# Two attention passes of a graph network: the next group's softmax chain is cut into pieces, its turned one-hots move to ScalarE, and the last group's chain stands alone

### What does this kernel compute?

```python
h = (x @ W).reshape(n, HEADS, OUT_DIM)
a_src = jnp.einsum('nhc,hc->nh', h, att_src)
a_dst = jnp.einsum('nhc,hc->nh', h, att_dst)
e = jax.nn.leaky_relu(a_src[src] + a_dst[dst], NEG_SLOPE)
m = jax.ops.segment_max(e, dst, num_segments=n)
e = jnp.exp(e - m[dst])
denom = jax.ops.segment_sum(e, dst, num_segments=n)
alpha = e / (denom[dst] + 1e-16)
out = jax.ops.segment_sum(h[src] * alpha[:, :, None], dst, num_segments=n)
```

### What does the change do?

The turns now pass `after`, the number of groups that are still to come (3 for "three or more"), and the turn before the remainder is unrolled. On VectorE each block of the chain is cut into pieces, one behind each add; a piece begins with `made()`, the wait for what the piece before issued, in place of the waits inside a block. The first two scans move ahead of the adds. With one head, the two batches of one-hots (four at a time by a broadcast compare) become 16 single compares, one behind each add. With eight heads, ScalarE makes the turned one-hots by two activations. For the last group (`after == 1` in group 24) the chain is not between the adds of group 24, but all of it behind them; TensorE's and ScalarE's parts of it move likewise. `SUM_BANKS` holds the same four banks as before.

```diff
+            for b in range(RING):
+                group(TURNS - 1, b, False, min(3, LEFT + RING - 1 - b))
             for b in range(LEFT):
-                group(TURNS, b, False)
+                group(TURNS, b, False, LEFT - 1 - b)
...
+                def target_onehots(g, reused):
+
+                    act.wait_ge(*ph.at("dloc_in", 16 * (g + 1)))
+                    if reused:
+                        act.wait_ge(*ph.at("ad_mm", 2 * g))
+                    nc.scalar.activation(onehot_T, dloc_T, ACT.Abs, bias=iota_col[:, 0:1], scale=-1.0).then_inc(ph("far"), 1)
+                    act.wait_ge(*ph.at("far", g + 1))
+                    nc.scalar.activation(onehot_T, onehot_T, ACT.Relu, bias=ones[:, 0:1], scale=-1.0).then_inc(ph("turned"), 1)
...
                     if heads > 1 and after > 0:
+                        target_onehots(g + 1, True)
                         block_onehots(ROUND * g + ROUND, (2 * b + 2) % RING, not first_group)
...
+                    if heads > 1 and after == 1:
+                        scores_of(g + 1, it + (b + 1) // RING, (b + 1) % RING, True)
...
-                            if k == 4:
+                        if after > 1:
+                            if k == 1:
                                 end_rows(g + 1)
-                            if k in (5, 6):
-                                targets(g + 1, tile_of, k - 5, True)
-                            if k == 7:
+                            if k in (4, 7):
+                                targets(g + 1, tile_of, k // 7, True)
+                            if k == 5:
                                 end_cols(g + 1)
-                            if k == 10:
+                            if k == 9:
                                 maxima(g + 1)
...
+                    if after == 1:
+                        sources(g + 1, it + (b + 1) // RING, (b + 1) % RING, True)
+                        end_rows(g + 1)
+                        for half in range(2):
+                            targets(g + 1, tile_of, half, True)
+                        end_cols(g + 1)
+                        maxima(g + 1)
...
+                def step_onehot(g, b, k, reused):
+
+                    if reused and k % GROUP == 0:
+                        dve.wait_ge(*ph.at("mm", ROUND * g + k - 2 * GROUP))
+                    nc.vector.tensor_scalar(onehot_b[(2 * b + k // GROUP) % RING][:, k % GROUP, :], iota_row[:, :],
+                                            dloc[:, bass.ds(ROUND * g + k, 1)], None, ALU.is_equal).then_inc(ph("onehot"), 1)
+
+                def made():
+                    dve.wait_ge(seq.semaphore, seq.base + seq.n)
...
+                    ratios(g, first_group)
+                    if after > 1:
+                        step_forward(g + 1, True)
+                    rescale(g, regs[0])
+                    if after > 1:
+                        step_backward(g + 1, True)
                     if heads > 1:
                         scale(b, 1)
...
+                        if heads == 1 and after > 0:
+                            step_onehot(g + 1, bn, k, not first_group or k >= GROUP)
+                        if after > 1:
+                            if k == 1:
+                                link_carry()
+                            if k == 2:
+                                link_ends(g + 1)
+                            if k == 3:
+                                link_scans()
+                            if k == 4:
+                                link_out(g + 1, True)
+                            if k == 6:
+                                group_ends(g + 1)
+                            if k == 7:
+                                group_forward(g + 1)
+                            if k == 8:
+                                group_backward(g + 1)
+                            if k == 9:
+                                target_scores(g + 1)
+                            if k == 10:
+                                tops(g + 1, bn, True)
+                            if k == 11:
+                                with_targets()
+                            if k == 12:
+                                sloped()
+                            if k == 13:
+                                exponents(g + 1)
+                            if k == 14:
+                                old_exponent()
...
-                        if after > 0:
-                            if k == 1:
-                                step_maxima(g + 1, True)
-                            if k == 5:
-                                linked_steps(g + 1, True)
-                            if k == 7 and heads == 1:
-                                block_onehots(ROUND * g + ROUND + GROUP, (2 * b + 3) % RING, True)
-                            if k == 8:
-                                group_maxima(g + 1)
-                            if k == 11:
-                                exponents(g + 1, bn, True)
-                            if k == 14:
-                                weights(g + 1, bn, True)
-                                if heads > 1:
-                                    scale(bn, 0)
+                    if after == 1:
+                        link_carry()
+                        step_forward(g + 1, True)
...
+                        old_exponent()
+                    if after > 0:
+                        weights(g + 1, bn, True)
+                        if heads > 1:
+                            scale(bn, 0)
```

More of the change, by code:

```diff
@@ L25 @@
 ROUNDS = STEPS // ROUND
-SUM_BANKS = (0, 1, 2, 3)
+SUM_BANKS = {1: (0, 1, 2, 3), HEADS: (0, 1, 2, 3)}
 RING = 3
@@ L357, in turns @@
             for b in range(RING):
-                group(0, b, b == 0)
-            with loop(1, TURNS) as it:
+                group(0, b, b == 0, 3)
+            with loop(1, TURNS - 1) as it:
                 for b in range(RING):
-                    group(it, b, False)
+                    group(it, b, False, 3)
+            for b in range(RING):
+                group(TURNS - 1, b, False, min(3, LEFT + RING - 1 - b))
             for b in range(LEFT):
-                group(TURNS, b, False)
+                group(TURNS, b, False, LEFT - 1 - b)
         def rounds(engine, body, count):
@@ L821, in attention_phase @@
                 if heads > 1:
+                    target_onehots(0, False)
                     for g in range(2):
@@ L824, in attention_phase, with group @@
                         block_onehots(GROUP * g, g, False)
-                exps(0, 0)
+                exps(0, 0, False)
                 if heads == 1:
                     scales(0, 0)
-                def group(it, b, first_group):
+                def group(it, b, first_group, after):
                     g = RING * it + b
-                    after = 2 if it is not TURNS else LEFT - 1 - b
                     if heads > 1 and after > 0:
+                        target_onehots(g + 1, True)
                         block_onehots(ROUND * g + ROUND, (2 * b + 2) % RING, not first_group)
                         block_onehots(ROUND * g + ROUND + GROUP, (2 * b + 3) % RING, True)
+                    if heads > 1 and after == 1:
+                        scores_of(g + 1, it + (b + 1) // RING, (b + 1) % RING, True)
                     if after > 0:
-                        exps(g + 1, (b + 1) % RING)
+                        exps(g + 1, (b + 1) % RING, True)
                         if heads == 1:
                             scales(g + 1, (b + 1) % RING)
-                    if heads > 1 and after > 1:
+                    if heads > 1 and after > 2:
                         scores_of(g + 2, it + (b + 2) // RING, (b + 2) % RING, not first_group)
@@ L1265, in rescale @@
                     if heads == 1:
-                        pe.wait_ge(*ph.at("onehot", 4 * g + 1))
+                        pe.wait_ge(*ph.at("onehot", ROUND * g + 1))
                     else:
@@ L1280, in attention_phase, with group @@
                 sources(1, 0, 1, True)
-                def group(it, b, first_group):
+                sums = SUM_BANKS[heads]
+                def group(it, b, first_group, after):
                     g = RING * it + b
-                    after = 2 if it is not TURNS else LEFT - 1 - b
                     if after > 0:
@@ L1299, in group @@
                                 pe.wait_ge(*ph.at("scaled", 4 * g + k // 4 + 1))
-                        if not (first_group and k < 4):
-                            pe.wait_ge(*ph.at("added", ROUND * g + k - 3))
-                        nc.tensor.matmul(banks[SUM_BANKS[k % 4]][:, 0:D + w], onehot_b[(2 * b + k // GROUP) % RING][:, k % GROUP, :],
+                        if not (first_group and k < len(sums)):
+                            pe.wait_ge(*ph.at("added", ROUND * g + k - len(sums) + 1))
+                        nc.tensor.matmul(banks[sums[(ROUND * b + k) % len(sums)]][:, 0:D + w],
+                                         onehot_b[(2 * b + k // GROUP) % RING][:, k % GROUP, :],
```

(117 more changed lines are left out.)

13 lines of the change are left out of this document (6 added, 7 removed).

### Where does the old version spend its time?

How to read it: one execution, slowest core, us unless ns; L and a number is a source line. 1 busy time by engine, 2 the same in 40 slices (tenths; PEclk the granted TensorE clock), 3 DMA queues, 4 the chain that set the end, 5 groups by cost and what they waited for, 6 DMA issues and landing times. The chain is left out here.

```text
span 3433.6 us, 57353 instructions
## 1 busy us (share of the span) xinstructions
PE 2542.9 (74%) x11170; PEld 1807.8 (53%) x11171; DVE 2358.7 (69%) x6774; ACT 1238.3 (36%) x2727; POOL 2190.6 (64%) x2233
## 2 busy tenths in 40 slices
PE   4779999964676665688888898888889636666661
PEld 3456666642454443466666676666666424444440
DVE  8766666644666666666666546777774448888888
ACT  2122222212333333566666453333333423333331
POOL 0067777737777774677777407777771367777774
PEclk8789999986877777799999999999999867777776
DMA  3145555544444443688888613333332044444441
GB/s 90 45 142 173 174 171 169 172 100 114 126 125 126 125 125 47 212 263 261 264 261 263 141 47 102 103 102 102 101 102 24 29 120 129 127 127 128 128 89 37
DMA packets 235559, 453.84 MB, mean 132 GB/s; under 512 B 49949, under 2 KB 149685, under 8 KB 235446
## 3 DMA queue, kind: packets, MB, share of 16 engines
q0 software_dynamic: 99840, 274.68, 30.6%
q1 hardware_dynamic: 135606, 178.02, 15.4%
HBM read 380.24 MB, written 72.28 MB: 132 GB/s over the span
## 5 line engine op out<-in xcount | busy, mean ns | idle before, releaser
L1664 DVE TENSOR_TENSOR acc<-acc,psum 128x256 f32 (+2 forms) x2080 | 877.5, 422 | 417.2 <-PE psum L1148 259.8
L1148 PE MATMUL psum<-G,onehot 128*128 128x256 f32 x2496 | 770.0, 404 | 147.4 <-DVE acc L1664 126.1
L1148 PEld LDWEIGHTS psum<-G,onehot 128*128 128x128 f32 x2496 | 426.0, 190 | 377.0 <-DVE acc L1664 277.5
L687 POOL DMA_INDIRECT G<-table_gcn,srcI x416 | 394.9, 949 | 304.5 <-DVEq L1620 175.0
L687 POOL DMA_INDIRECT G<-table_msg,srcI x416 | 394.8, 949 | 173.7 <-issue 87.4
L687 POOL DMA_INDIRECT G<-table_gate,srcI x416 | 407.0, 978 | 146.9 <-issue 89.2
L1302 PE MATMUL psum<-G,onehot 128*128 128x258 f32 (+1 forms) x576 | 229.5, 553 | 3.9 <-DVE G L1856 1.0
L1180 PE MATMUL psum<-w_gate,HT 128*128 128x256 f32 x832 | 218.8, 386 | 0.0
L687 POOL DMA_INDIRECT G<-table_heads,srcI x144 | 151.1, 1049 | 92.5 <-DMA table_heads<-H 48.9
L866 ACT ACTIVATE HT<-HT 128x512 f32<-128x512 f32 x104 | 65.5, 630 | 367.3 <-DVE HT L1673 367.3
L1996 DVE SCALAR_TENSOR_TENSOR G<-H,G 128x256 f32<-128x256 f32 x416 | 175.7, 423 | 31.7 <-issue 15.0
(11 more groups left out here) (313 smaller groups left out, 4989.4 us busy)
## 6 DMA issues: line engine op xcount, KB each, us to landing
H<-gate_rows SPq DMA_DIRECT2D x416, 128.0 KB
gate_rows<-HT SPq DMA_DIRECT2D x52, 512.0 KB
HT<-dloc_rows SPq DMA_DIRECT2D x52, 512.0 KB, 4.4
gate_rows<-Q SPq DMA_DIRECT2D x46, 512.0 KB
HT<-in_edge_attr SPq DMA_DIRECT2D x52, 128.0 KB
G<-table_gcn,srcI POOLq DMA_INDIRECT x416
G<-table_gate,srcI POOLq DMA_INDIRECT x416
G<-table_msg,srcI POOLq DMA_INDIRECT x416
```

Of the source, the lines that this page charges most:

```text
L687: pool.indirect_dma_start(out=places[b][:, k, 0:width], out_offset=None, in_=table, in_offset=bass.IndirectOffsetOnAxis(ap=srcI[:, step:st ...
L1148: nc.tensor.matmul(banks[4 + k % 2][:, 0:D], onehot[:, k, :], G[:, k, 0:D], start=True, stop=True).then_inc(ph("mm"), 1)
L1664: nc.vector.tensor_tensor(acc[:, bass.ds(reg, 1), 0:width], acc[:, bass.ds(reg, 1), 0:width], banks[sums_in[k % len(sums_in)]][:, 0:width] ...
```

### How fast was the old version?

| what | before |
|---|---|
| time, median of 3 | 3428.46 us |
| the profiled execution: its time, its span | 3435.48 us, 3433.6 us |
| whole span, busy: PE / DVE / ACT / POOL | 74% / 69% / 36% / 64% |
| one-head pass, 900 to 1200 us: PE / DVE / ACT / POOL busy | 209.24 / 201.30 / 95.33 / 230.85 us |
| eight-head pass, 3000 to 3100 us: PE / DVE / ACT / POOL busy | 68.56 / 88.06 / 37.87 / 77.61 us |
| scatter matmuls of the passes (L1302): first and last start | 808.1 us, 3366.0 us |

### Faster or slower?

About level: a run takes 0.34% more time than it did.

The changed kernel takes 3438.38 us (median of 9 runs, 3434.9 to 3450.24), the kernel before 3428.19 us (median of 9, 3425.68 to 3429.89): the ratio is 1.0034, with a 95% interval of 1.0023 to 1.0044. The change makes the kernel slower by 10 us.

The account below looks back on a forecast made before the run. POOL's gathers were taken to bound the long middle of both passes. Gains of 7.5 + 6 + 5 + 4 = 22 us gave 3406 us, rounded to 3408, range 3388 to 3428.

Parts of the forecast that it names:

- POOL sets the pace, so VectorE's finer pieces buy nothing by themselves in the middle: Both passes' middle: a group of 16 gathers takes 21.3 us whatever VectorE does; time must come from quicker gathers and tails.
- The compare that leaves VectorE saves 7.5 us: Eight-head pass: with the bf16 compare of turned one-hots off VectorE, 26 gathers save 0.29 us each, 7.5 us.
- Six us from quicker gathers with one head: One-head pass: single compares replace broadcast one-hots, saving a fifth of 33 us of excess gather time, 6 us.
- Five and four us from the tails: Behind the last gathers: VectorE, 14 us behind, keeps up with the chain cut; nets 5 us eight heads, 4 one.
- The way to the slower side, ScalarE's exponents waited for in the open and VectorE slower than POOL: Eight-head pass: VectorE 0.6 us per group over POOL's pace (16 us), each lone chain 4 us more: 3452 us; slower 0.11.

### Why was the prediction wrong?

Forecast were 3408 us; measured were 3438. The main cause is the length of the gathers in the eight-head pass: 1.139 us on average, against 1.044 before. Over 416 gathers that is a loss of 39.8 us, where a gain of 7.5 was forecast. 35.0 us of the lost time are 21 gathers that start in VectorE's link scans (two short scans that carry the running maxima from step to step) and are held to the end of the row scaling behind them: the change moved the link scans from behind add 5 to behind add 3, right ahead of that scaling (add 3 is VectorE's fourth adding of a product from PSUM in a group). With only a wait added between the two, the kernel took 3415.86 us; with that scaling two adds later, 3398.58. With the change in the eight-head pass alone it took 3466.36. So the joint is shown to be the cause; what in the chip makes scans and scaling hold a gather together is open.

**POOL sets the pace, so VectorE's finer pieces buy nothing by themselves in the middle.** The first half was right: POOL never waited in the eight-head pass of the changed kernel, and VectorE's idle time there grew without any gain. The second half is the step that failed. It treated "POOL sets the pace" as "VectorE's order does not matter". VectorE's order sets how long POOL's gathers last, and so the pieces did not buy nothing but cost: in 24 of the 26 groups the cut put the scans and the scaling side by side with no wait between, 1.9 us without a gap. The forecast had the mechanism in hand, a gather stretched under a VectorE instruction, and priced it for the one instruction that was taken away.

**The compare that leaves VectorE saves 7.5 us.** Right as a term: in the kernel before, 24 gathers that ran through the compare lost 7.3 us, and none do now. With the compare put back on VectorE, in a place right ahead of a scaling, the kernel took 10.3 us more than the changed one. The term was small beside the joint.

**Six us from quicker gathers with one head.** Right in kind, too small: what the gathers of the pass take over 948 ns each fell by 10.5 us (29.3 to 18.8). In the kernel before, 50 gathers that started in a pair of broadcast compares (0.69 us each) lost 12.3 us; the single compares that took their place, 0.30 us each, held almost none (31 gathers that started in such a compare alone lost 0.3 us).

**Five and four us from the tails.** Right in kind, both twice as large: from the last gather's end to the end of the adds 50.1 became 40.7 us with eight heads, 39.2 became 30.2 with one. The way was not quite the one forecast, that group 24 would be added while the last rows land: with eight heads its adds began 2.1 us after the last gather's end on GpSimd. VectorE begins group 24 0.9 us before the last gather ends, where it was 10.9 us behind, so it had fallen behind by less than the 14 us of the forecast; from there to the last group's sums it takes 27.2 us instead of 25.1, which is what the lone chain costs. The kernel with the one-head change alone took 3427.8 us and did not show its gain: its eight-head pass was 19.5 us longer, with six stalls of VectorE, 20.8 us in all, that the kernel before lacks. Added to the change in the eight-head pass, the one-head change did show: 3466.36 became 3438.38 us, and 20.7 us of that lie in the one-head pass by the traces.

**The way to the slower side, ScalarE's exponents waited for in the open and VectorE slower than POOL.** It did not happen: VectorE waited at the start of 23 of the 26 groups, 1.6 to 5.7 us at a time, behind the scores of rows that had just landed, and POOL for nobody. The kernel was slower for another reason, which the forecast did not name.

The Trainium skill, in "SBUF — State Buffer", section "SBUF: two separate sides", says that VectorE and GpSimd share a pair of SBUF ports by an exclusive lock, which an instruction of VectorE with two SBUF inputs takes only against a GpSimd instruction that reads SBUF; and that whoever starts first has it for the whole instruction. The trace agrees for the scalings: 51 of 54 gathers under way when a scaling began lost less than 200 ns, and gathers that started in one lost its rest. It does not agree for the bf16 compare, which kept 24 gathers 0.3 us longer that were under way when it began. The Trainium skill, in "SBUF — State Buffer", section "SBUF: two separate sides" with its part "Who interferes with whom", has the descriptors of GpSimd's DMAs wait while VectorE runs in a two-port mode, and says that in its own probe a `tensor_tensor` did not stall a DMA. Here the scalings are TENSOR_TENSOR instructions and held the gathers; the measurement decides. Had the forecast gone through the new order with the lock in mind, it would have met scans and scaling side by side, though the page has no price for the two together.

### What carries over to other kernels?

Where GpSimd's gathers set the pace, look on the other engines not only for what is long but for what stands side by side: count, for each gather, which VectorE instruction was in flight when it started, and what followed that instruction without a gap. Before taking waits out of VectorE's stream, see which instructions with two SBUF inputs become neighbours, and put an instruction that reads PSUM between them, or leave the wait; both gave time back here (40 and 22.5 us). An engine with slack can still be the one that costs, and a wait added to it can make the kernel faster.

### What did the runs show of the hardware?

The hold can reach over instructions. Gathers that started in the link scans lost up to 1.71 us, more than the 1.19 us of the scaling that ended the run, so the scans and the scaling held them as one. The weights and the scaling behind them (L1909, L1917) did the same: seven gathers that started in the weights were let go 1.41 us after these began, at the scaling's end. The Trainium skill, in "SBUF — State Buffer", section "SBUF: two separate sides", speaks of the lock for one instruction; this case adds that neighbours can keep it between them. But they need not. With a wait, or an add, behind the scans, gathers that started in the first scan were let go as it gave way to the second, at a loss of at most 0.20 us. With the compare right ahead of a scaling, six gathers were let go at the compare's end and one was not. What decides was not tried.

Not every run of SBUF-only instructions holds. In the message layer of the kernel before, 97 gathers started in runs of single compares (128x128 fp32 with one tensor input, 0.30 us each, four and more in a row; 25 of them in a run that a bias add opens), and all together they lost 1.2 us. Those that held had two tensor inputs, or were the bf16 compare. The compare also held gathers that were already under way when it began, by 0.3 us with eight heads (24 gathers, 7.3 us), where a scaling held almost none. Each of the 24 ended 0.12 us behind the compare's end, so what counted was when the compare ended: with the compare put back in another place, a gather that started 0.02 us ahead of it, and would have ended 0.2 us behind it anyway, lost nothing. Why the two instructions differ was not tried.

Where gathers set the pace, the pattern repeats itself: VectorE's group begins when rows land, so the same scan can meet a gather's start in group after group. In the changed kernel 23 of the 24 groups with the joint had a gather that started in the link scans, 20 of them within 0.1 us of the first scan's start. That this is why the loss was so even was not tried by itself.
